# Attention scores over one head's 32 rows of the array, a head per PSUM bank, with q projected per batch and fetched through DRAM

## The diff under test

- A score matmul contracts over 32 rows only: head g's queries at partitions 32g to 32g+31 against the same rows of `kt`, one copy of the keys for all heads. The order of units goes round the heads, and a unit of the other kind, two heads away, stands between.
- A unit is one head in one PSUM bank: query blocks 0 and 2, then 3, then 1 for the maximum; key blocks 0, then 1 and 3, then 2 for the exponential. It is 12 units a step of each kind, where it was 11. VectorE's 16 reductions a step stay, and ScalarE has 12 exponentials where it had 11.
- q is projected once per batch (three matmuls for all 16 heads, not for four), written to DRAM as high, high, low and zero rows, and read back as 256 KB a step.
- The maximum's rows reach `qs` by two DMAs a step, where it was eight; the key copies fall away.
- The zeroing of the experts' buffer moves from ScalarE's queue to GpSimd's, over steps 4 to 8; GpSimd's work in a step has another order; the combination of the experts' rows goes at 7/3 steps a batch, where it was 5/2.

```diff
-MX_UNITS = ((0, 0, 4), (1, 0, 2), (1, 2, 2)) + tuple((i, g, 1) for i in (2, 3) for g in range(G))
-EX_UNITS = tuple((i, g, 1) for i in (0, 1) for g in range(G)) + ((2, 0, 2), (2, 2, 2), (3, 0, 4))
-NU = len(MX_UNITS)
+UNITS = (((0, 0), (2, P)), ((3, 0),), ((1, 0),))
+EXP_UNITS = (((0, 0),), ((1, 0), (3, T - P)), ((2, 0),))
+NU = G * len(UNITS)
 RING = 3
...
+def head_mx(w):
+    return w % G
+def head_ex(w):
+    return (w + 2) % G
...
-LAG = dict(xa=0, kv=1, kd=2, q=3, mx=4, m=5, ex=6, pvl=7, pvT=7, yT=11, c=12)
-PER_BATCH = ("xa", "kv", "kd", "yT", "c")
+LAG = dict(xa=0, q=1, kv=1, qd=2, ql=3, mx=4, m=5, ex=6, pvl=7, pvT=7, yT=11, c=12)
+PER_BATCH = ("xa", "q", "kv", "qd", "yT", "c")
...
-MOE_AT = tuple(FFN_AT + 1 + (b * 5) // 2 for b in range(NB))
+MOE_AT = tuple(FFN_AT + 1 + (b * 7) // 3 for b in range(NB))
...
+                    sp.dma_start(qd[b % 2, :, 0, :, :], qh[:, :].bitcast(F32)).then_inc(s_qd[b % 2], 16)
+                    sp.dma_start(qd[b % 2, :, 1, :, :], qh[:, :].bitcast(F32)).then_inc(s_qd[b % 2], 16)
+                    sp.wait_ge(s["ql"], b + 1)
+                    sp.dma_start(qd[b % 2, :, 2, :, :], ql[:, :].bitcast(F32)).then_inc(s_qd[b % 2], 16)
...
+                    sp.dma_start(qs[:, n % 4, :].bitcast(F32), qd[b % 2, j * G:(j + 1) * G, :, :, :]).then_inc(s_qs[n % 4], 16)
...
                     for r in range(2):
-                        for i in range(TT):
-                            sp.dma_start(qs[R_MAX + r:P:32, n % 4, bass.ts(i, P)].bitcast(F32),
-                                         ms[r * G * TT + i:(r + 1) * G * TT:TT, n % 2, :].bitcast(F32))\
-                                .then_inc(s_mrow[n % 4], 16)
...
-                        sp.dma_start(kpad[r, b % 2, g, :].bitcast(F32), kf[r, :].bitcast(F32)).then_inc(s_kpad[b % 2], 16)
+                        sp.dma_start(qs[R_MAX + r:P:32, n % 4, :].bitcast(F32), ms[r * G * TT:(r + 1) * G * TT, n % 2, :].bitcast(F32))\
+                            .then_inc(s_mrow[n % 4], 16)
...
                 def max_scores(w):
...
-                    o = ps[:, PS_MX + w % RING, 0:gn * cols].rearrange("p (g c) -> p g c", g=gn)
-                    pe.matmul(o, qs[:, n_mx % 4, bass.ts(i, P)], kpad[:, kb, g0:g0 + gn, 0:cols], start=True, stop=True,
-                              skip_group_check=True).then_inc(s["mx_ps"], 1)
+                    for i, first in UNITS[w // G]:
+                        cols = (i + 1) * P
+                        t = pe.matmul(ps[:, bank, first:first + cols], qs[r, n_mx % 4, bass.ts(i, P)], kt[r, kb, 0:cols],
+                                      start=(first == 0), stop=True, skip_group_check=True)
+                    t.then_inc(s["mx_ps"], 1)
...
                 def exp_scores(w):
...
-                    for h in range(gn):
-                        pe.matmul(o[:, h, :], kpad[:, kb, g0 + h, bass.ts(i, P)], qs[:, n_ex % 4, i * P:T],
-                                  start=(h == 0), stop=False, skip_group_check=True)
-                    masks.append(o[:, :, 0:P])
+                    for i, first in EXP_UNITS[w // G]:
+                        pe.matmul(ps[:, bank, first:first + T - i * P], kt[r, kb, bass.ts(i, P)], qs[r, n_ex % 4, i * P:T],
+                                  start=(first == 0), stop=False, skip_group_check=True)
...
-                    b = n // NJ
-                    mm3(misc, wsth[:, n % NJ, :], wstl[:, n % NJ, :], xa[:, b % 2, 0, :], xa[:, b % 2, 1, :]).then_inc(s["q_ps"], 1)
+                    mm3(misc, wsth[:, 0, :], wstl[:, 0, :], xa[:, n % 2, 0, :], xa[:, n % 2, 1, :]).then_inc(s["q_ps"], 1)
...
-                units(0)
+                units(0, 1)
                 pv(2, "pvl")
-                units(1)
+                units(2, 3)
                 max_rows()
-                units(2)
-                pv(3, "pvl")
-                units(3)
+                units(4, 5)
                 q_proj()
-                units(4, 5)
+                units(6, 7)
                 pv(0)
-                units(6)
+                units(8, 9)
                 pv_turn()
-                units(7, 8)
-                units(9)
+                units(10, 11)
...
-                        i, g0, gn = MX_UNITS[w]
-                        cols = (i + 1) * P
+                        g = head_mx(w)
...
-                        for h in range(gn):
-                            part = slice(h * cols, (h + 1) * cols)
+                        for i, first in UNITS[w // G]:
+                            part = slice(first, first + (i + 1) * P)
                             r = dve.tensor_tensor_reduce(
...
+                for k in range(ZDMAS):
+                    if u == ZERO_FROM + k // ZERO_STEP:
+                        pool.dma_start(xs_zero[k, :, :], zt[:, :]).then_inc(ld["zero"], 16)
```

More of the change, by code:

```diff
@@ L57 @@
 C_CAUSALT = C_CAUSAL + P
-C_LOWQ = C_CAUSALT + P
-C_LOWK = C_LOWQ + 1
+C_KONE = C_CAUSALT + P
+C_LOWK = C_KONE + 1
 C_HALF = C_LOWK + 1
@@ L71, with exp_cols @@
 R_MAX = 3 * DH
-MX_UNITS = ((0, 0, 4), (1, 0, 2), (1, 2, 2)) + tuple((i, g, 1) for i in (2, 3) for g in range(G))
-EX_UNITS = tuple((i, g, 1) for i in (0, 1) for g in range(G)) + ((2, 0, 2), (2, 2, 2), (3, 0, 4))
-NU = len(MX_UNITS)
-assert len(EX_UNITS) == NU
+UNITS = (((0, 0), (2, P)), ((3, 0),), ((1, 0),))
+EXP_UNITS = (((0, 0),), ((1, 0), (3, T - P)), ((2, 0),))
+NU = G * len(UNITS)
 RING = 3
[L79 to L90, removed]
+PV_ORDER = (0, 1, 3, 2)
+EX_DONE = {i: G * (1 + c) for c in range(len(EXP_UNITS)) for i, _ in EXP_UNITS[c]}
+PP_AT = (0, T, 2 * T)
+PP = 2 * T + T // 2
+assert NU % RING == 0
+def head_mx(w):
+    return w % G
+def head_ex(w):
+    return (w + 2) % G
+def exp_cols(c):
+    i, first = EXP_UNITS[c][-1]
+    return first + T - i * P
+ROW_DMAS = 16 * 2
+QUERY_DMAS = 16 * 3
 NX = 4
@@ L95 @@
 PAD = NT // 2
-LAG = dict(xa=0, kv=1, kd=2, q=3, mx=4, m=5, ex=6, pvl=7, pvT=7, yT=11, c=12)
-PER_BATCH = ("xa", "kv", "kd", "yT", "c")
+LAG = dict(xa=0, q=1, kv=1, qd=2, ql=3, mx=4, m=5, ex=6, pvl=7, pvT=7, yT=11, c=12)
+PER_BATCH = ("xa", "q", "kv", "qd", "yT", "c")
 XSLOT = {LAG[w] % NJ: w for w in ("kv", "yT", "c")}
 STEPS = NSTEP + max(LAG.values())
-EARLY = {8: 0, 10: 1, 12: 2, 14: 3}
+EARLY = {8: 0, 10: 1}
+EARLY_POOL = {12: 1}
+EARLY_SP = {2: 0, 13: 2}
+ZERO_FROM = LAG["mx"]
+ZERO_STEP = 3
 ROUTE_AT = {LAG["mx"] + k: k for k in range(6)}
@@ L151, in build @@
         masked = sb("masked", [P, RING, T], BF16)
[L152 to L153 removed]
+        wsth = sb("wsth", [P, 2, P], F32R)
+        wstl = sb("wstl", [P, 2, P], F32R)
         xa = sb("xa", [P, 2, 2, T], F32R)
[L155 removed]
+        kt = sb("kt", [P, 3, T], F32R)
         kh = sb("kh", [P, T], F32R)
[L157 removed]
         kvs = sb("kvs", [P, T])
@@ L160, in build @@
         qh = sb("qh", [P, T], F32R)
+        ql = sb("ql", [P, T], F32R)
         qr = sb("qr", [P, T])
@@ L169, in build, with pp_tile @@
         ms = sb("ms", [2 * G * TT, 2, P], F32R)
-        pp = sb("pp", [P, G * sum(T - i * P for i in range(TT))])
+        pp = sb("pp", [P, G, PP])
         ident = cst[:, C_ID:C_ID + P]
-        def pp_tile(i):
-            first, cols = G * sum(T - j * P for j in range(i)), T - i * P
-            return pp[:, first:first + G * cols].rearrange("p (g c) -> p g c", g=G)
+        def pp_tile(g, i):
+            c = EX_DONE[i] // G - 1
+            first = PP_AT[c] + dict(EXP_UNITS[c])[i]
+            return pp[:, g, first:first + T - i * P]
         scope_r = ExitStack()
@@ L255, in build @@
         s = {n: sem(f"s_{n}") for n in names}
-        s_kpad = [sem(f"s_kpad{i}") for i in range(2)]
+        s_qd = [sem(f"s_qd{i}") for i in range(2)]
+        s_qs = [sem(f"s_qs{i}") for i in range(4)]
         s_mrow = [sem(f"s_mrow{i}") for i in range(4)]
@@ L313, in _ @@
             sp.dma_start(bet[:, :], beta.rearrange("(a d) -> a d", a=1).to_broadcast([P, D])).then_inc(ld["bet"], 16)
-            sp.wait_ge(s["kz"], 2)
+            sp.wait_ge(s["zt"], 1)
             for par in range(2):
-                for g in range(G):
-                    sp.dma_start(kpad[32 * g + R_MAX:32 * g + R_MAX + 2, par, g, :].bitcast(F32), ones[:, :].bitcast(F32))\
-                        .then_inc(ld["ones"], 16)
+                sp.dma_start(qd[par, :, 3, :, :], zt[:, 0:T]).then_inc(ld["qz"], 16)
             def attn_in(b):
@@ L350, in step @@
                     attn_in(b)
+                b = at(u, "qd")
+                if b is not None:
+                    sp.wait_ge(s["qh"], b + 1)
+                    if b >= 2:
+                        sp.wait_ge(s_qs[NJ - 1], 16 * (b - 1))
+                    sp.dma_start(qd[b % 2, :, 0, :, :], qh[:, :].bitcast(F32)).then_inc(s_qd[b % 2], 16)
+                    sp.dma_start(qd[b % 2, :, 1, :, :], qh[:, :].bitcast(F32)).then_inc(s_qd[b % 2], 16)
+                    sp.wait_ge(s["ql"], b + 1)
+                    sp.dma_start(qd[b % 2, :, 2, :, :], ql[:, :].bitcast(F32)).then_inc(s_qd[b % 2], 16)
+                n = at(u, "ql")
```

(149 more changed lines are left out.)

72 lines of the change are left out of this document (26 added, 46 removed).

## What the kernel has to compute

```python
def reference(x, Wc_down, Wq_up, Wkv_up, Wc_proj, ...):       # x: 16 batches x 512 tokens x 128
    xn = layernorm(x)
    return x + attn(xn) + moe(xn)

def attn(x):                                                   # 16 heads of 8, one k and v for all heads
    latent = x @ Wc_down                                       # 128 -> 64
    q = (latent @ Wq_up).reshape(B, T, 16, 8)
    k, v = split(latent @ Wkv_up, 8)
    att = einsum('bthd,bsd->bhts', q, k) / sqrt(8)
    att = softmax(where(causal, att, -inf))
    return einsum('bhts,bsd->bthd', att, v).reshape(B, T, 128) @ Wc_proj
# moe: 8 experts, top 2, 128 -> 512 -> 128 with gelu, then a layernorm with gamma and beta
```

## Where the time went without the edit

| what | value |
|---|---|
| median time | 1206.52 us |
| profiled execution's own time | 1203.39 us |
| span of that execution | 1201.3 us |
| TensorE busy | 1074.4 us (89%) |
| weight loads (beside TensorE) | 705.5 us (59%) |
| VectorE busy | 703.3 us (59%) |
| ScalarE busy | 647.7 us (54%) |
| GpSimd busy | 517.4 us (43%) |
| mean granted TensorE clock | 0.965 |

### One profiled run, no edit

One profiled execution on the slowest core, in us unless ns is written; L12 is line 12 of the kernel. 1 busy time (PEld: TensorE's weight loads), 2 busy tenths in 40 slices (PEclk: granted clock), 3 DMA queues, 4 the chain that ended last, 5 costly groups with the idle time before them and its releaser, 6 DMA issues. The chain is left out here.

```text
span 1201.3 us, 21990 instructions
## 1 busy us (share of the span) xinstructions
PE 1074.4 (89%) x7147; PEld 705.5 (59%) x7147; DVE 703.3 (59%) x2962; ACT 647.7 (54%) x1274; POOL 517.4 (43%) x520
## 2 busy tenths in 40 slices
PE   4757789999999999999999999997989899989970
PEld 4734446566666667777777776564656555555540
DVE  7647787777777721111111127876887877877821
ACT  3314457767666743333333347665676677665750
POOL 8621045765765411111111104645554655544545
PEclk9997899999999999999999999998999999998985
DMA  8464011211211144444444414020110111110111
GB/s 241 169 254 172 19 31 60 75 51 54 75 53 51 62 181 150 149 150 150 150 149 150 152 69 132 20 62 26 56 44 22 60 34 49 55 29 24 33 40 35
DMA packets 68672, 106.22 MB, mean 88 GB/s; under 512 B 10880, under 2 KB 37952, under 8 KB 68560
## 3 DMA queue, kind: packets, MB, share of 16 engines
q1 hardware_dynamic: 52880, 54.73, 14.5%
q0 software_dynamic: 13808, 39.88, 9.8%
q10 hardware_dynamic: 1872, 10.22, 2.1%
HBM read 59.14 MB, written 41.42 MB: 84 GB/s over the span
## 5 line engine op out<-in xcount | busy, mean ns | idle before, releaser
L933 DVE CUSTOM_DVE_ANT_0 masked<-later,ps 128x128 bf16<-128x128 f32 (+3 forms) x1024 | 445.4, 483 | 142.8 <-PE ps L507 137.0
L675 ACT ACTIVATE pp<-ps 128x512 f32<-128x512 f32 (+1 forms) x704 | 371.8, 560 | 239.6 <-PE ps L537 236.1
L507 PE MATMUL ps<-kpad,qs 128*128 128x512 f32 (+1 forms) x704 | 316.3, 452 | 56.4 <-DVE nm L933 30.5
L523 PE MATMUL ps<-qs,kpad 128*128 128x512 f32 (+3 forms) x1024 | 279.0, 324 | 4.0 <-DMA qs<-ms 2.7
L507 PEld LDWEIGHTS ps<-kpad,qs 128*128 128x128 f32 x704 | 136.5, 194 | 196.7 <-issue 82.1
L661 ACT ACTIVATE hb<-ps,wt 128x512 f32<-128x512 f32 x156 | 106.7, 687 | 174.1 <-PE ps L459 169.6
L523 PEld LDWEIGHTS ps<-qs,kpad 128*128 128x128 f32 x1024 | 186.2, 192 | 21.0 <-ACT pp L675 4.4
L548 PE MATMUL ps<-pp,vv 128*32 128x512 f32 (+3 forms) x2048 | 193.1, 450 | 1.0 <-ACT pp L675 1.0
L1106 POOL TENSOR_TENSOR qs<-qr,qh 128x512 fp32r<-128x512 f32 x64 | 82.0, 1282 | 213.1 <-ACT qr L640 147.7
L537 PE MATMUL ps<-causal_t,ident_b 128*128 128x128 bf16 (+2 forms) x704 | 158.3, 255 | 0.0
L469 PE MATMUL ps<-wt,hb 128*128 128x128 f32 x1248 | 145.6, 275 | 0.0
(11 more groups left out here) (122 smaller groups left out, 1048.3 us busy)
## 6 DMA issues: line engine op xcount, KB each, us to landing
xs<-zt ACTq DMA_DIRECT2D x13, 768.0 KB, 9.3
xg<-xs SPq DMA_DIRECT2D x39, 256.0 KB, 2.8
xs<-yo SPq DMA_DIRECT2D x39, 256.0 KB, 2.0
xr<-in_L_attn_x_dram SPq DMA_DIRECT2D x32, 256.0 KB, 5.2
xhl<-xt SPq DMA_DIRECT2D x16, 512.0 KB, 2.9
xa<-xhl SPq DMA_DIRECT2D x16, 512.0 KB, 3.7
qs<-ms SPq DMA_DIRECT2D x512, 2.0 KB
out_dram<-xr SPq DMA_DIRECT2D x16, 256.0 KB, 2.3
```

What stands on the lines that cost most here:

```text
L507: pe.matmul(o, qs[:, n_mx % 4, bass.ts(i, P)], kpad[:, kb, g0:g0 + gn, 0:cols], start=True, stop=True, skip_group_check=True).then_inc(s[" ...
L523: pe.matmul(o[:, h, :], kpad[:, kb, g0 + h, bass.ts(i, P)], qs[:, n_ex % 4, i * P:T], start=(h == 0), stop=False, skip_group_check=True)
L675: act.activation(pp_tile(i)[:, g0:g0 + gn, :], ps[:, PS_EX + w % RING, 0:gn * cols].rearrange("p (g c) -> p g c", g=gn), ACT.Exp, scale=SC ...
L933: r = dve.tensor_tensor_reduce(out=masked[:, w % RING, part], in0=later[:, T - cols:T], in1=ps[:, PS_MX + w % RING, part], scale=-1.0, sca ...
```

## Timing with the edit

The kernel now needs 4.9% less time.

| | before | after |
|---|---|---|
| median time of four executions | 1205.39 us | 1148.99 us |
| ratio, 95% interval | | 0.9506 (0.9412 to 0.9600) |
| profiled execution's span | 1201.3 us | 1138.4 us |
| mean granted TensorE clock | 0.965 | 0.901 |

The account below looks back on a forecast made before the run. TensorE was taken to bound both attention stretches, with VectorE setting the pace after the change. Half of the gap from about 750 to about 560 us, about 95 us, off 1206 us gave about 1110 us, range 1045 to 1190 us.

Parts of the forecast that it names:

- TensorE as the bound of the kernel before: Both attention stretches: TensorE sets the time, busy all of 145 us ahead of the experts, 138.55 of 150 us behind.
- Row quarters working at once: Score matmuls: two to three run at once, saving TensorE some 3 us a step; taking turns instead, about 1170 to 1195 us.
- 95 us from both attention stretches: Attention, about 750 us together: could shrink to about 560 us at VectorE's share; half that gap, about 95 us, is taken.
- some 3 us less TensorE work a step: Attention steps: two to three scores running at once take some 3 us a step off TensorE.
- VectorE as the new pace: Attention steps: TensorE falls below VectorE, whose 16 reductions a step stay and set the pace, at 73% to 77% share.
- The clock as the way to slower: Most of both attention stretches: less busy TensorE drops to 1.2 GHz, giving about 1260 us; chance of slower overall 0.11.
- taking half of the gap: Attention: only about 95 us counted, because of three banks between engines and the experts' rows' combination holding VectorE up.
- The projection of q once per batch: Attention steps: three projection matmuls of 0.39 us, at most 1.2 us a step on TensorE; three quarters of that goes.
- q's splitting on ScalarE and GpSimd as no limit: Attention steps: ScalarE and GpSimd lose q's splitting, which was not the limit; no size given.
- Expert block and start unchanged: Experts' stretch and kernel start: both stay as they were, with no gain counted.

## Looking back

### Why the time was forecast rightly and the reason was not

The forecast was 1110 us with a range of 1045 to 1190 us; 1148.99 us was measured. The direction held, and the gain is 56 us where 95 us were forecast. But the gain has another cause than the forecast gave, so that the number lies inside the range is in part luck.

**The main cause.** The gain comes from the parts beside the overlap of row quarters. With every score matmul put back to all 128 rows, so that no two overlap, the rest of the change stays and the kernel takes 1151.69 us, a ratio of 0.9544 (0.9523 to 0.9565) to before; with the overlap it is 0.9506 (0.9412 to 0.9600). Of the 55 us, collecting the experts' rows every 7/3 steps in place of 5/2 gives 18 us by itself in the kernel before (1188.28 us; the time behind the last step's maxima falls from 57.87 to 34.58 us), and the zeroing of the experts' buffer, taken off ScalarE's queue as well, some 4.5 us more by the medians (1183.75 us; the intervals of these two runs overlap). The other 32 us belong to the projection of q per batch and what came with it (fewer early steps, fetching q, fewer row transfers, no key copies, the new units); these were not run singly. The traces put them at the start, where the first of the 64 attention steps comes 6.9 us earlier than with those two parts alone and the six steps behind it take 6.3 us less, at 8.5 us in steps 7 to 28, the rest of those ahead of the experts, and at 9.4 us in the 35 steps behind them, where TensorE's waits for GpSimd's part of q are gone (14.6 us in six waits with those two parts alone).

**TensorE as the bound of the kernel before: right ahead of the experts.** It was busy for all of 145 us there. A step took 11.16 us on the mean of a cycle of four (44.63 us), and less TensorE work made it shorter. Behind the experts it was busy for 138.55 of 150 us and waited at times, also for q (below).

**Row quarters working at once: right.** Four scores start within 0.01 us, and the four take 0.32 us to the next mask where they take 0.59 us over all rows one behind the other, a factor of 1.8. The Trainium skill, "TensorE: Matmul & The Clock Gate", section "Why this matters for your kernels", gives a speedup of 3.07 for four such matmuls of 512 columns, and says that one with 32 rows takes as long as one with 128 and that only running them together gains. The trace agrees with the second: with all four heads' scores in the first 32 rows, so that none can overlap, a record of 256 columns takes 0.28 us at the full clock, as over all rows. For the first the direction agrees, and no run here has four of 512 columns in a row.

**95 us from both attention stretches: the step that failed.** The forecast expected some 3 us less TensorE work a step, VectorE as the new pace, and took half of the way there, 95 of about 750 us, as if the clock stayed. The 64 steps, less the stretch with the experts, gave 21.7 us (744.6 to 722.9 us in the profiled executions). Where the clock was full the step did shrink by as much as the sum needs: from 11.16 us to 9.41 us (37.63 us in four), 16% where 95 of 750 us are 13%. Of these 1.75 us the overlap makes 1.35 us, since with all rows the step is 10.76 us (43.05 us in four). VectorE did not become the pace there: of those 37.63 us TensorE's records cover 37.04 and VectorE's 31.19. What keeps the step from falling further was not tested.

In steps 7 to 28 the overlap is worth 19.5 us against the kernel with all rows. It is given back elsewhere: steps 1 to 7 take 94.75 us for 85.59, and the 35 steps behind the experts 421.90 us for 421.00, although the overlap leaves TensorE less to do. What differs there is the granted clock, 0.83 with the overlap and 0.97 without, over 420 us each. In the ten of these 35 steps where both had the full clock the overlap saves 8.8 us; in the 17 where it was below full with the overlap alone it costs 12.0 us.

**The clock as the way to slower: named rightly, of a smaller size, its condition too narrow.** It was the forecast's strongest way to a loss (about 1260 us), for a TensorE that is less busy. One case of it in the changed kernel, TensorE's timeline and VectorE's, then the view of stretches: TensorE waits 6.30 us for VectorE, whose reduction stands behind a combination of the experts' rows, and the next 9 us run at 0.50, the lower level (1.2 GHz).

```profile
853.36 0.47 PE L530 MATMUL ps<-kt,qs 32*128 32x128 f32 x1 [6.30 <-DVE nm L956]
...
850.19 1.14 DVE L1008 SCALAR_TENSOR_TENSOR mix<-gy,gate,mix 128x128 f32<-128x128 f32 x4 [4.63 <-ACT mix L753]
```
```profile
846.00:853.00 7.00, 1.05 (x12) 0.39 (x11) 2.74 (x15) 2.72 (x7) 1.19 (x3) 0.71 0.14 47
853.00:862.00 9.00, 8.64 (x44) 4.40 (x44) 6.61 (x31) 4.05 (x9) 5.96 (x6) 0.50 0.28 90
```

VectorE itself is idle for 4.63 us of that wait, until ScalarE has done its part of the combination, which waits for the rows that GpSimd gathers. From 690 to 1110 us VectorE is idle before its part of the combination for 24.5 us, 12 times (26.7 us before the change, 21.5 us with all rows). The forecast named the combination among the reasons for taking half of the gap; less work on TensorE hardly changes this wait.

It isn't only waits. With all four heads' scores in the first 32 rows TensorE was busy for 90.00 of 90 us and the clock was 0.52, over all rows busy for 89.55 us and the clock 1.00; the instructions are the same in number and columns, and the two kernels differ in the rows of the score matmuls and the values that follow from them. That the clock is what eats the gain behind the experts rests on these comparisons and is not shown by itself; two attempts to raise it with added mask matmuls reached 0.86 and 0.89 and settled nothing.

**The projection of q once per batch: not measured alone.** Three quarters of at most 1.2 us a step were counted, 0.9 us. The step with all rows is 0.40 us shorter than before (11.16 to 10.76 us); five more score matmuls and one more mask a step stand against the saving, and no run parts the two.

**q's splitting on ScalarE and GpSimd as no limit: wrong behind the experts.** In the kernel before, TensorE waited there four times for GpSimd's low part of q, 13.7 us in all and 5.7 us at the longest, by the view of waits from 690 to 1110 us. With q once per batch no such wait is left.

```profile
PE ps L507 <- POOL qs L1106: 13.7, 4, 5.7
```

**Expert block and start unchanged: half right.** The experts' stretch stayed at 302.35 us (303.99 before), but the first step came 15.6 us earlier, where the forecast had no change, and the time behind the last step, which it left out, shrank by 24 us. These two make up for what the overlap failed to give. So the number came out inside the range by terms that the sum didn't have.

### What to carry to other kernels

Price each part of a change by the stretch in which it acts, the end of the kernel included: a schedule constant was worth 18 us of 56, more than the change's main idea, which was worth 2.7 us by the medians. When a full-width operation on zeros is replaced by narrow ones that run together, read the granted clock of every stretch after it; the saved time can come back as a lower clock. To judge an overlap, take it away while keeping the clock, as matmuls over all 128 rows did; with 32 rows at a time and no overlap the run measured the clock more than the overlap.

### What the runs showed of the hardware that was not expected

TensorE without a gap in its records can run at half clock: 1619.23 us with 32 rows at a time against 1151.69 us with the same matmuls over 128 rows, the mean clock of the profiled executions 0.67 and 0.975. In the changed kernel too it falls without a wait, here in two neighbouring stretches ahead of the experts, TensorE busy for all of the first, at the full clock, and for 4.94 of 5 us of the second:

```profile
222.00:226.00 4.00, 4.00 (x48) 2.09 (x46) 2.87 (x18) 2.76 (x7) 2.90 (x3) 1.00 0.41 119
226.00:231.00 5.00, 4.94 (x28) 2.00 (x25) 3.21 (x14) 2.96 (x7) 3.87 (x4) 0.68 0.17 56
```

The time of an execution goes with its clock: 1140.20, 1142.25 and 1155.73 us of the changed kernel came at mean clocks of 0.901, 0.902 and 0.888, while four executions with all rows lay between 1151.22 and 1152.67 us at 0.972 to 0.975. Repeated mask matmuls of 128 columns cost 0.06 us each (20 in 1.29 us).
